# Edge ranges from counted column heads, expert weights loaded beside the placing, and a regrouped output copy in a two-layer graph network

**Trace summary.** How to read it: one execution, slowest core, us unless ns; L and a number is a source line. 1 busy time by engine, 2 the same in 40 slices (tenths; PEclk the granted TensorE clock), 3 DMA queues, 4 the chain that set the end, 5 groups by cost and what they waited for, 6 DMA issues and landing times. The chain is left out here.

```text
span 6087.6 us, 92716 instructions
## 1 busy us (share of the span) xinstructions
PE 5210.9 (86%) x28038; PEld 3825.9 (63%) x28039; DVE 2974.7 (49%) x5693; ACT 1134.8 (19%) x2472; POOL 3072.9 (50%) x2762
## 2 busy tenths in 40 slices
PE   8397999999968777999999999579999998546997
PEld 7355777777745556777777777356666666245664
DVE  8734454444358447676666666331111111545443
ACT  0041222222122131222212121220000000511221
POOL 0207777777501116666666665047767675002554
PEclk9898999999989798999999999789999999656999
DMA  1123333333210133434343343145555554242334
GB/s 53 40 90 96 108 109 112 109 107 113 81 67 0 34 111 109 138 114 139 115 138 129 124 134 108 45 149 189 182 181 185 175 185 155 87 143 44 58 58 89
DMA packets 373424, 669.73 MB, mean 110 GB/s; under 512 B 127148, under 2 KB 269418, under 8 KB 369779
## 3 DMA queue, kind: packets, MB, share of 16 engines
q0 software_dynamic: 136384, 345.36, 20.3%
q1 hardware_dynamic: 222866, 310.78, 15.1%
q10 hardware_dynamic: 14112, 12.85, 0.6%
HBM read 508.51 MB, written 166.63 MB: 111 GB/s over the span
## 5 line engine op out<-in xcount | busy, mean ns | idle before, releaser
L607 POOL DMA_INDIRECT e_rows<-table,e_edge x2400 | 2644.8, 1102 | 1468.5 <-issue 729.2
L830 PE MATMUL e_dense<-wide,x 128*120 128x256 f32 x7644 | 1713.3, 381 | 0.9 <-ACT x L794 0.9
L830 PEld LDWEIGHTS e_dense<-wide,x 128*120 128x120 f32 x7644 | 1377.8, 183 | 274.9 <-issue 40.9
L661 PE MATMUL e_total<-e_rows,e_hot 128*64 128x256 f32 x4800 | 1143.7, 393 | 103.4 <-DMA e_rows<-table,e_edge 96.7
L661 PEld LDWEIGHTS e_total<-e_rows,e_hot 128*64 128x64 f32 x4800 | 652.9, 141 | 520.7 <-issue 85.0
L640 DVE TENSOR_TENSOR wide<-wide,e_total 128x128 f32 x300 | 86.3, 288 | 1738.6 <-PE e_total L669 1720.9
L815 PE MATMUL e_bank<-x 128*128 128x98 bf16 x4680 | 442.4, 232 | 146.3 <-DVE e_heavy L777 88.8
L815 PEld LDWEIGHTS e_bank<-x 128*128 128x128 bf16 x4680 | 385.5, 159 | 173.8 <-issue 101.5
L794 ACT ACTIVATE x<-e_bank 128x490 f32<-128x490 f32 x624 | 340.1, 597 | 306.7 <-PE e_bank L815 303.5
L648 ACT ACTIVATE e_by_node<-e_total 64x256 f32<-64x256 f32 x300 | 113.1, 377 | 1430.3 <-PE e_total L661 1430.1
L771 DVE TENSOR_TENSOR x<-code_id,e_code 128x1470 bf16<-128x1470 bf16 x208 | 349.9, 1682 | 0.0
(11 more groups left out here) (427 smaller groups left out, 5809.0 us busy)
## 6 DMA issues: line engine op xcount, KB each, us to landing
adjacency_blocks<-x SPq DMA_DIRECT2D x26, 2940.0 KB, 9.1
x<-adjacency_blocks SPq DMA_DIRECT2D x78, 720.0 KB, 4.3
e_rows<-table,e_edge POOLq DMA_INDIRECT x2400
x<-adjacency_blocks SPq DMA_DIRECT2D x26, 780.0 KB, 4.2
table<-wide SPq DMA_DIRECT2D x147, 128.0 KB, 1.7
x<-x_rows SPq DMA_DIRECT2D x14, 896.0 KB, 11.1
x<-in_x_in SPq DMA_DIRECT2D x1, 6272.0 KB, 23.8
normed_rows<-ky_xn SPq DMA_DIRECT2D x49, 128.0 KB, 1.7
```

Of the source, the lines that this page charges most:

```text
L607: nc.gpsimd.indirect_dma_start(out=self.rows[:, j, m, :], out_offset=None, in_=k.table, in_offset=bass.IndirectOffsetOnAxis(ap=self.edge[b ...
L661: last = self.nc.tensor.matmul(self.total[j][0:WINDOW, 0:C], self.hot[:, j, m, :], self.rows[:, j, m, :], start=(m == 0), stop=(m == SUB - 1))
L830: product = self.nc.tensor.matmul(self.out[0:VIRTUAL, 0:C], self.block[:, t, :], self.k.rows[:, t, :], start=(t == 0), stop=(t == TILES - 1))
```

**Old kernel.**

| what | before |
|---|---|
| median time | 6090.68 us |
| profiled execution: its time, its span | 6089.42 us, 6087.6 us |
| PE, DVE, POOL busy, share of the span | 86%, 49%, 50% |
| granted TensorE clock, 50 to 250 us / 250 to 300 us | 1.00 / 0.54 |
| one-hots of 128x2048 (L366), 98 of them, mean | 1224 ns |
| one-hots of 128x784 (L368), 98 of them, mean | 559 ns |
| iota on GpSimd (L339) | from 5.61 us, 5.66 us |
| 128x1568 shift on VectorE (L356) / the like before it (L355) | from 6.22 us, 6.38 us / 1.19 us |
| edge records gathered on GpSimd (L349), 13 of them | 204.63 to 227.64 us |
| last work of the router stage on VectorE ends | 5453 us |
| weights' transfers at about 370 GB/s, until | 5487 us |
| gates' store (L2727) and last copy (L2985), issue to landing | 6.1 us and 21.9 us |
| packets of the last copy, and its bytes | 144, 6.40 MB |

**Task.**

```python
deg = segment_sum(ones_like(dst), dst, num_segments=N)
deg_inv_sqrt = where(deg > 0, rsqrt(maximum(deg, 1)), 0.0)
norm = deg_inv_sqrt[src] * deg_inv_sqrt[dst]
out = segment_sum(h[src] * norm[:, None], dst, num_segments=N)
...
top_vals, top_idx = top_k(logits, 2)
w = softmax(top_vals)              # w_full: w at the chosen experts, 0 elsewhere
for e in range(8):
    h = gelu(xn @ W1[e] + b1[e], approximate=False)
    y = y + (h @ W2[e] + b2[e]) * w_full[..., e, None]
return x + y
```

**Patch.** The host also passes `dst_rows`, the same edges' `dst` as 1568 rows of 128. The first entries of those rows (the heads) are spread to all partitions. For each of the 49 tiles VectorE counts, for every node of the tile, how many heads are below it; that names one row, which GpSimd gathers (49 gathers in 7 batches), and a second count within that row gives the node's first edge. Degrees are differences of neighbouring first edges, which go through DRAM. The loads of the experts' weights are issued in the first block of `place_rows`, ahead of the gates' store, and no longer at the end of the router stage. The copy to the output goes by 125 rows of 12800 numbers.

```diff
 # setup_stage, sync
+sp.dma_start(heads_i[:, :], k.ins["dst_cols"][0].partition_broadcast(P)).then_inc(s_heads_in, 16)
 sp.dma_start(dst[:, :], k.ins["dst_cols"]).then_inc(s_load, 16)
...
-sp.dma_start(k.start_dram, start[:, :]).then_inc(s_there, 16)
-sp.wait_ge(s_there, 16)
+flat = k.start_dram.rearrange("t p -> (t p)")
+sp.dma_start(k.start_dram[0:TILES], start[:, :]).then_inc(s_there, 16)
+sp.dma_start(k.start_dram[TILES:TILES + 1], k.ones[0:1, :]).then_inc(s_there, 16)
+sp.wait_ge(s_there, 32)
...
+sp.dma_start(start_after[:, :], flat[1:PADDED + 1].rearrange("(t p) -> t p", p=P)).then_inc(s_after, 16)
 # gpsimd; the power for the root moves behind the gathers of the records
+for b in range(TILES // BATCH):
+    pool.wait_ge(s_column_i, b + 1)
+    for t in range(b * BATCH, (b + 1) * BATCH):
+        nc.gpsimd.indirect_dma_start(out=in_column[:, t, :], out_offset=None, in_=k.ins["dst_rows"],
+            in_offset=bass.IndirectOffsetOnAxis(ap=column_i[:, t:t + 1], axis=0)).then_inc(k.s_columns[b], 16)
 # vector
-with dve.Fori(0, TRIPS) as i:      # the one-hots
...
+dve.wait_ge(s_heads_in, 16)
+nc.vector.tensor_copy(heads[:, :], heads_i[:, :]).then_inc(s_heads, 1)
...
+for b in range(TILES // BATCH):
+    mine = slice(b * BATCH, (b + 1) * BATCH)
+    for t in range(b * BATCH, (b + 1) * BATCH):
+        if t > 0:
+            dve.wait_ge(s_below, t)
+        nc.vector.tensor_scalar(below[:, :], heads[:, :], node_id[:, t:t + 1], 0.0, ALU.is_lt, ALU.add,
+                                accum_out=column[:, t:t + 1]).then_inc(s_below, 1)
+    dve.wait_ge(s_below, (b + 1) * BATCH)
+    nc.vector.tensor_scalar(column[:, mine], column[:, mine], -1.0, 0.0, ALU.add, ALU.max).then_inc(s_column, 1)
+    dve.wait_ge(s_column, b + 1)
+    nc.vector.tensor_copy(column_i[:, mine], column[:, mine]).then_inc(s_column_i, 1)
+for t in range(TILES):
+    if t % BATCH == 0:
+        dve.wait_ge(k.s_columns[t // BATCH], 16 * BATCH)
+    if t > 0:
+        dve.wait_ge(s_inner, t)
+    nc.vector.tensor_scalar(below[:, 0:P], in_column[:, t, :], node_id[:, t:t + 1], 0.0, ALU.is_lt, ALU.add,
+                            accum_out=inner[:, t:t + 1]).then_inc(s_inner, 1)
+nc.vector.scalar_tensor_tensor(first_edge[:, :], column[:, :], float(P), inner[:, :], ALU.mult, ALU.add).then_inc(s_edge_step, 1)
 nc.vector.tensor_copy(start[:, :], start_ps[0:TILES, P:2 * P]).then_inc(s_start, 1)
...
+nc.vector.tensor_tensor(deg_t[:, :], start_after[:, :], start[:, :], ALU.subtract).then_inc(s_deg_t, 1)
 # tensor
-nc.tensor.matmul(deg_ps[:, 0:TILES], low_hot[u][:, :, m], high_hot[u][:, :, m], ...)   # 1568 of them
...
+nc.tensor.transpose(start_ps[0:TILES, P:2 * P], first_edge[:, :], k.ident[:, :]).then_inc(s_first, 1)
...
+nc.tensor.transpose(deg_ps[:, 0:TILES], deg_t[:, :], k.ident[0:TILES, 0:TILES]).then_inc(s_deg, 1)
 # router_stage, sync, its last line
-load_expert_weights(nc, sp, k)
 # place_rows, sync
+load_expert_weights(nc, sp, k)
 sp.wait_ge(s_g, 1)
 sp.dma_start(k.expert_rows[:, C:ROW].rearrange("(t p) e -> p t e", p=P), gates[:, :, :]).then_inc(s_stored, 16)
 # multiply_stage, sync
-sp.dma_start(k.out, k.sum_dram[0:NODES, :]).then_inc(s_out, 16)
+pieces = lambda rows: rows.rearrange("(a b) c -> a (b c)", a=125)
+sp.dma_start(pieces(k.out), pieces(k.sum_dram[0:NODES, :])).then_inc(s_out, 16)
```

More of the change, by code:

```diff
@@ L242, in setup_stage @@
     R = DUO_ROUNDS
+    BATCH = 7
     with stage(nc) as (sb, pb, sem):
@@ L246, in setup_stage @@
         part = sb("part", [P, 2, COLS], I32)
[L247 to L252, removed]
+        code_t = sb("code_t", [P, DUO_COLS], BF16)
+        low_t = sb("low_t", [P, DUO_COLS], BF16)
+        heads_i = sb("heads_i", [P, COLS], I32)
+        heads = sb("heads", [P, COLS])
+        below = sb("below", [P, COLS], BF16)
+        node_id = sb("node_id", [P, TILES])
+        column = sb("column", [P, TILES])
+        column_i = sb("column_i", [P, TILES], I32)
+        inner = sb("inner", [P, TILES])
+        in_column = sb("in_column", [P, TILES, P], I32)
+        first_edge = sb("first_edge", [P, TILES])
+        start_after = sb("start_after", [TILES, P])
+        deg_t = sb("deg_t", [TILES, P])
+        deg = sb("deg", [P, TILES])
         root = sb("root", [P, TILES])
         linked = sb("linked", [P, TILES])
-        before = sb("before", [P, P])
-        of_tile = sb("of_tile", [TILES, P])
         start = sb("start", [TILES, P])
@@ L261, in setup_stage @@
         duo_node = sb("duo_node", [DUO_ROUND, R])
-        record = sb("record", [DUO_ROUND, R, P, 3], I32)
+        record = in_column[:, :, :].rearrange("p t e -> p (t e)")[0:DUO_ROUND, 0:3 * R * P].rearrange("p (r e f) -> p r e f", r=R, f=3)
         duo_i = sb("duo_i", [DUO_ROUND, R, P], I32)
         duo = [sb(f"duo_{n}", [DUO_ROUND, R, P]) for n in ("high", "low")]
-        code_t, low_t = low[:, 0:DUO_COLS], high[:, 0:DUO_COLS]
         weight_t = dst[:, 0:DUO_COLS].bitcast(F32)
@@ L282, in setup_stage @@
         duo_ps = [pb(f"duo_ps{b}") for b in range(4)]
[L283 to L288, removed]
+        s_load, s_heads_in, s_src, s_x, s_zero, s_const, s_iota = (sem(n) for n in (
+            "dst_loaded", "heads_loaded", "src_loaded", "x_loaded", "zeroed", "const_ready", "iota_ready"))
+        s_heads, s_below, s_column, s_column_i, s_inner, s_edge_step, s_after, s_deg_t, s_deg, s_degs, s_r, s_half = (sem(n) for n in (
+            "heads_ready", "heads_counted", "columns_ready", "columns_whole", "inner_counted", "first_edges", "starts_after", "degrees_ready", "degrees_turned", "deg_copied", "root_ready", "half_ready"))
+        s_first, s_start, s_there, s_by_round, s_by_duo, s_duo_start = (sem(n) for n in (
+            "starts_ready", "starts_copied", "starts_stored", "starts_by_round", "starts_by_duo", "duo_starts"))
         s_duo, s_codes, s_duo_turned, s_duo_copied, s_stored = (sem(n) for n in ("duo_steps", "duo_codes", "duo_turned", "duo_copied", "codes_stored"))
@@ L302, in _ @@
                 sp.wait_ge(s_start, 1)
-                sp.dma_start(k.start_dram, start[:, :]).then_inc(s_there, 16)
-                sp.wait_ge(s_there, 16)
-                starts = k.start_dram.rearrange("t p -> (t p)")[FIRST_DENSE:NODES]
+                flat = k.start_dram.rearrange("t p -> (t p)")
+                sp.dma_start(k.start_dram[0:TILES], start[:, :]).then_inc(s_there, 16)
+                sp.dma_start(k.start_dram[TILES:TILES + 1], k.ones[0:1, :]).then_inc(s_there, 16)
+                sp.wait_ge(s_there, 32)
+                starts = flat[FIRST_DENSE:NODES]
                 sp.dma_start(by_round[:, :, :], starts.rearrange("(r p two) -> r p two", p=DUO_ROUND, two=2)).then_inc(s_by_round, 16)
+                sp.dma_start(start_after[:, :], flat[1:PADDED + 1].rearrange("(t p) -> t p", p=P)).then_inc(s_after, 16)
                 sp.wait_ge(s_left, 2)
@@ L321, in _ @@
                 nc.gpsimd.memset(k.ones[:, :], 1.0).then_inc(s_const, 1)
-                nc.gpsimd.memset(before[:, :], 0.0).then_inc(s_zero, 1)
-                pool.wait_ge(s_zero, 2)
+                pool.wait_ge(s_zero, 1)
                 nc.gpsimd.affine_select(out=k.ident[:, :], in_=k.ident[:, :], compare_op=ALU.not_equal, fill=1.0, base=0,
                                         pattern=[[-1, P]], channel_multiplier=1).then_inc(s_const, 1)
-                nc.gpsimd.iota(count_b[:, :, :], pattern=[[1, P], [0, 16]], base=0, channel_multiplier=0,
+                nc.gpsimd.iota(node_id[:, :], pattern=[[P, TILES]], base=0, channel_multiplier=1,
                                allow_small_or_imprecise_dtypes=True).then_inc(s_iota, 1)
@@ L329, in _ @@
                 nc.gpsimd.memset(k.zero_b[:, :], 0.0).then_inc(s_const, 1)
-                nc.gpsimd.affine_select(out=before[:, :], in_=before[:, :], compare_op=ALU.is_ge, fill=1.0, base=0,
-                                        pattern=[[-1, P]], channel_multiplier=1).then_inc(s_before, 1)
                 nc.gpsimd.iota(key[0][:, :], pattern=[[1, GROUPS + 1]], base=0, channel_multiplier=0,
@@ L342, in _ @@
                                allow_small_or_imprecise_dtypes=True)
-                pool.wait_ge(s_degs, 2)
-                pool.wait_ge(s_half, 1)
-                nc.gpsimd.tensor_tensor(root[:, :], deg[:, 1, :], k.half[:, 0:1].to_broadcast([P, TILES]), ALU.pow).then_inc(s_r, 1)
+                for b in range(TILES // BATCH):
[3 more added lines that the diff above has]
+                                                     in_offset=bass.IndirectOffsetOnAxis(ap=column_i[:, t:t + 1], axis=0)).then_inc(k.s_columns[b], 16)
                 pool.wait_ge(s_duo_start, 1)
@@ L350, in _ @@
                                                  in_offset=bass.IndirectOffsetOnAxis(ap=duo_start[:, r:r + 1], axis=0)).then_inc(k.s_record, 16)
+                pool.wait_ge(s_degs, 1)
+                pool.wait_ge(s_half, 1)
+                nc.gpsimd.tensor_tensor(root[:, :], deg[:, :], k.half[:, 0:1].to_broadcast([P, TILES]), ALU.pow).then_inc(s_r, 1)
```

(38 more changed lines are left out.)

**After the run.** The kernel now needs 1.3% less time.

| | before | after |
|---|---|---|
| median time, us | 6091.02 (6082.05 to 6093.92, 4 runs) | 6013.36 (6003.2 to 6026.2, 4 runs) |
| ratio, 95% interval | | 0.9872, 0.9859 to 0.9886 |
| profiled execution: time, span | 6089.42, 6087.6 | 6026.2, 6024.4 |

The change won 77.7 us by the medians.

What follows compares the result with a forecast made beforehand. In each of three touched places one chain was taken to be all that runs. The sum 6090.7 - 68 (setup) + 1 (store, degrees) - 18 (weights) gave 6005 us; predicted 6003 us, range 5964 to 6024.

Steps and rivals of the forecast that it cites:

- the 67 us net: Setup: edge starts ready near 130 us instead of 198, 68 us won, less about 1 us given back.
- the 183 us of one-hots: Setup: VectorE's one-hots, from 14.85 us until edge starts at 198.12 us, go away with their 1568 matmuls.
- 49 counts: Setup on VectorE: counts over 128x1568 replace the one-hots, estimated 2.0 us each, 98 us in all, from near 11.5 us.
- The short counts: Setup: 49 counts over 128x128, about 0.33 us each, 16 us.
- the gathers stay hidden: Setup: gathers of about 1.5 us each fit beside a batch of 14 us of counting.
- the additional store and the turned degrees: Setup: the extra store and the turned degrees give back about 1 us of the gain.
- The weights: Router's end: issue from 5456.0 to 5478.2 moves beside the placing, which ends 3 to 4 us later; 18 us net.
- The output copy: Kernel's end: the last copy already moves 44 KB a packet at about 290 GB/s, so it was given nothing.
- The way to a slower kernel: Setup: GpSimd gathers hold counts to 4.2 us each, 206 us; starts near 238 us, time about 6114 us; slower 0.02.
- the sum's silent step: Behind the setup: unstated assumption that later stages keep their length; the sum has no term for them.

**Why the prediction was right.**

Predicted were 6003 us, between 5964 and 6024; measured were 6013.36 us, 77.7 us less than before. The main cause is the setup: the first edges of the nodes are ready at 124.1 us and not at 198.1 us, and the stage right behind the setup runs 75.6 us earlier. With the setup's change alone the kernel took 6025.9 us beside 6090.2 us. The second cause is the weights' loading beside the placing, 17.3 us in the traces; alone it took 6072.5 us beside 6090.2 us. That the forecast came within 10 us is in part luck: the setup gave 8.6 us more than the 67 us net that were forecast for it, and some 15 us were lost where the forecast put nothing. Point by point:

- That the 183 us of one-hots would go and 49 counts stand in their place was right. They were forecast at 2.0 us each from a reduction of the same size (1.79 us), and took 1.845 us and 0.083 us for the accumulator's read, one every 1.89 us. They began at 9.1 us and not 11.5 us, since only the cast ahead of them was held up beside GpSimd's iota (3.95 us; the casts of this size later in the setup take 0.96 us). The short counts, for whose 0.33 us no row had been named, took 0.39 us each. Forecast: starts at 130 us, 68 us won. Measured: 124.1 us, 74 us won.
- That the gathers stay hidden behind the counts was right: 948 ns each with 0.3 us between them, some 9 us for a batch, beside 13.5 us of counting.
- One microsecond was set aside for the additional store and the turned degrees. It wasn't needed: the records' first use came 75.2 us earlier, 1.2 us more than the starts.
- The weights: forecast were 22.2 us won and 3 to 4 us lost, 18 us net; measured were 24.6 us won and 7.3 us lost. The gates' store was issued 25.3 us into the placing, behind all of the weights' issues, and took 14.4 us to land (6.1 us before), so VectorE waited 9.75 us for the stage's end. Both terms were too small by 2 to 4 us, so that the difference came out right is luck.
- The output copy was given nothing, and gained nothing: 144 packets and 6.40 MB in both, and 23.5 us from its issue to the end beside 23.3 us before.
- The way to a slower kernel, that the gathers would stretch the counts to 4.2 us (a figure worked out from no row), didn't come about; the counts kept 1.845 us beside gathers of 948 ns. The Trainium skill, "SBUF — State Buffer", section "Who interferes with whom", has the tensor_scalar that also writes its accumulator outside of the forms that take the ports shared with GpSimd, and these two rows agree.
- What failed is the sum's silent step, that everything behind the setup would keep its length. The touched stages gave 93 us, and 77.7 us arrived. The setup's new code is 201 or 202 instructions longer on VectorE, which moves the loops behind it. The last sums over edges are a loop of 25 passes with 32 gathers each. There VectorE's sequencer, which runs its register, branch and semaphore instructions, now pauses 205 ns and not 87 ns ahead of the same instruction once in nearly every pass. The tenth gather of a pass runs beside the operations behind that pause and takes 1.35 us and not 1.23 us. The seventeenth took under 1.0 us in all passes before, and where it met the start of VectorE's one-hots it came 0.02 to 0.08 us ahead of them; now, in 16 of the 25 passes, it starts 0.05 to 0.10 us behind them and takes 1.41 to 1.46 us. On average a gather takes 987 ns and not 974 ns, 800 times. Two hundred and two idle instructions put into the kernel before, with nothing else changed, brought the gathers to 985 ns and the time from 6091.5 to 6104.0 us, 12.5 us (ratio 1.0017, 1.0008 to 1.0026); with 201 the pause stood where VectorE was busy, and the time was 6090.2 us. With 55 of them in the changed kernel the pause was gone, the gathers took 975 ns and the time was 6005.8 us, which is not clear of the changed kernel's spread. DRAM's new layout has no part in it: alone in the kernel before it moved the time by a factor of 1.0001.

93 - 12.5 = 80 us would be 6011 us; the remaining 2 to 3 us lie within the spread. The last sums also differ by themselves from execution to execution: in one profiled execution of each kernel they took 1021, 1007, 1001 and 1005 us in the four kernels with the pause at that place, and 1001, 986, 997, 1002 and 995 us in the five without it. The means are 1009 and 996 us, but the ranges touch, so one execution alone shows nothing. Not all of the loss lies there: between the end of layer 0's sums and layer 1's first sums the same four lost 2.6 to 4.2 us against the kernel before and the others 0.8 us at most, and the cause of that stays open.

In the last sums TensorE waits for gathers (idle ahead of those matmuls for 60.0 us before and 67.4 us after), and its granted clock over the stretch goes down a little; before and after (columns: window and length, busy us of PE, PEld, DVE, ACT and POOL, granted clock, DMA share, GB/s):

```profile
4130.00:5140.00 1010.00, 943.68 (x4196) 670.57 (x4195) 184.20 (x382) 58.26 (x158) 706.59 (x727) 0.97 0.58 181
```

```profile
4062.00:5092.00 1030.00, 956.32 (x4199) 676.35 (x4198) 184.02 (x381) 58.18 (x158) 715.12 (x725) 0.96 0.58 177
```

How much of the additional 20 us of that execution is the clock's and how much the gathers' was not separated.

**What to carry to other kernels.**

A stage that only one engine fills is priced by that engine's rows, and a reduction of the same size, plus the accumulator's read, was a good price for an operation that accumulates over its input (1.79 and 0.08 us, measured 1.89 us). A load moved to where others work wins its issue time, but what is issued behind it on the same queue lands later; price that too. When a gain is smaller than the stages that gave it, set equal instructions of the two traces against each other, stage by stage: the loss showed in a stage that nobody had touched, and padding the old kernel's code told its cause from chance.

**What the runs showed of the hardware.**

Where the code of a loop lies can cost time. In the kernel before, 201 idle instructions ahead of a loop on VectorE put a pause of 0.12 us in each pass where the engine was busy (6090.2 us), and 202 put it ahead of operations that a gather on GpSimd runs beside (6104.0 us). In the changed kernel, 256 or 257 instructions more than before (201 or 202 of the change and 55 idle ones) put the compared steps back as they had been (87 ns). Within the loop DMA moved one packet of instructions in 1010 us before and two in 1030 us after, so the pause, which comes in nearly every pass, doesn't go with a transfer of instructions. The Trainium skill, "Runtime: NRT & Kernel Launch", section "Instruction fetch mechanics", says that instructions come in blocks of 256 and that crossing a block costs little that is seen. The return after 256 or 257 would fit such blocks, but the pause was seen, in nearly every pass. That a block's border is its cause was not tried.

A gather of that loop takes 0.94 to 0.95 us alone. Beside VectorE's two 128x512 operations it depends on which starts first. The seventeenth gather of a pass, where it started within 0.2 us of the first of them, took 0.94 to 0.96 us when it started ahead of it or up to 41 ns behind (72 cases in the nine traces). When it started 46 ns or more behind, it took 1.34 to 1.47 us and ended some 0.1 us after the second (52 cases). So a shift of 0.1 us between the two engines cost 0.5 us on one of them.
